# First projections of the two attentions moved into the tail of the stage before, in a one-core decoder kernel

## The chip, the cores and the metric

The kernel runs on one core of a Trainium2 chip. The metric is the time of one execution on the device, in microseconds (us). TensorE (PE) multiplies matrices, VectorE (DVE) and ScalarE (ACT) do elementwise work and reductions, GpSimd (POOL) some elementwise work, and SyncE (SP) issues nearly all DMAs. The engines run their own instruction streams and meet at semaphores.

## The reference

Two layers of a decoder run on x (4 x 512 tokens of 256 features), with a context ctx (4 x 512 of 192 features). Each of six stages is followed by a residual add and a layer norm. In order: a hyena stage (a long convolution by FFT, two rounds of filter and gate, and an output projection), a cross attention with 16 heads of 64, a mixture of experts over tokens, a linear "flow" attention, a cross attention with 4 heads of 64, and a mixture of experts over sequences. The change touches the ends of the first and the fourth stage and the start of the two cross attentions that follow them:

```python
# hyena, per order i: v = _fft_conv(v, h.T); v = v * jnp.swapaxes(splits[i + 1], 1, 2)
return out @ W_out.T                       # hyena's output projection
return out @ Wo.T + bo                     # flow's output projection
# layer norm: (x - m) / jnp.sqrt(v + eps)
q = query @ w_q
kv = context @ w_kv
k, v = jnp.split(kv, 2, axis=-1)
scores = jnp.einsum('bhqd,bhkd->bhqk', q, k) * SCALE
attn = jax.nn.softmax(scores, axis=-1)
out = jnp.einsum('bhqk,bhkd->bhqd', attn, v)
```

Keys and values come from the context alone. Queries come from x after the norm of the stage before.

## The kernel before

The stages are written by hand, each as one function per engine (`hyena_tensor`, `hyena_vector`, `flow_tensor`, ...), and an engine runs its functions one after the other. Nothing reorders them: the order on an engine is the order of the code, and a wait holds back all that stands behind it on its engine.

**Tails.** The hyena stage ends in eight inverse transforms (L581), two per batch, each followed on VectorE by a gate (L717). `project_out` (L474) multiplies a batch of 512 tokens, called a group, with the output weights, in two pairs of tiles; `add_out` (L483) adds the pairs to x on VectorE; `norm_stats` (L404, L407), `norm_root` on GpSimd (L413, L415) and `norm_apply` (L426) do the layer norm; `norm_tensor` (L442) transposes the group on TensorE into PSUM and `feat_pair` (L457) copies it to `x_feat` on ScalarE. The flow stage ends in the same way, without the transforms. Of the four groups the tail finishes two; the third is transposed and the fourth normalised inside the attention.

**Attention.** An attention (n = 1 with 8 pairs of heads, n = 4 with 2 pairs) goes through units u, one for each batch and pair: 32 and 8 of them. For a unit `project` makes k (L755), v (L759) and q (L752) in PSUM bank 5, one after the other. Each is split in a high part, which ScalarE rounds to a short format (`high`, L850 to L856), and a low part, the residual, on VectorE (`low`, L907 to L912). SP then stacks the halves: four DMAs `at_kd<-at_kn` (L367) and four `at_qd<-at_qn` (L372). The scores of a step (L780) need both. A unit has 8 steps, and the projections of the next unit are spread over them; only unit 0 stands before the loop, in the order k, v, transposes of the third group, q. The first scores also wait for all of the attention's weights.

**Memory.** All stages share one region of 42,720 columns. `at_w` holds the projection weights. Those of attention 1 come in two slices: the first (1920 KB) while the hyena stage still runs, the second (1152 KB, L347), with `at_wout` (1024 KB, L360), over `hy_gate2`, which the output projections read. So SP issues the last two when all eight pairs are projected. For attention 4 the slice comes during the flow stage, and `at_wout` (256 KB) after its last projection. `mo_w1` are weights of the expert stage, fetched one slice per unit.

## Time and profile before

| | us |
|---|---|
| three runs, median (lowest, highest) | 1770.5 (1765.46, 1771.06) |
| profiled execution, its own time | 1769.38 |
| its span, first to last instruction | 1767.6 |
| TensorE busy | 1486.3 (84%) |
| VectorE busy | 1052.8 (60%) |
| ScalarE busy | 718.8 (41%) |
| GpSimd busy | 509.2 (29%) |

TensorE's mean granted clock over the span is 0.938 of full speed. A fp32 matmul of the program shows as two in the trace: the eight of an output projection are x16 there. Busy shares are means over stages with different limits, so what follows is read by stage. The last output projection of the hyena stage ends at 229.56 us and that of the flow stage at 1334.70 us.

### The profile page before, as it was taken

Reading aid. Unit: us, or ns where it says so; the run is one execution under the profiler, and the core shown is the slowest. Engines: PE = TensorE matmul, PEld = TensorE weight load, DVE = VectorE, ACT = ScalarE, POOL = GpSimd, SP = SyncE. Lnnn points to the kernel's source line nnn. Section 1 sums busy time; section 2 is a strip of 40 time slices with the busy share of each in tenths; the row PEclk is TensorE's granted clock in tenths of the full one; section 3 lists DMA queues with packets and bytes.
Section 4 is the critical chain, followed back from the end, with each engine's and each line's share of the span. In section 5 each row is a group of like instructions: output and inputs, shape, how many; then the busy total and the mean of one; then the engine's idle time right before and its main releaser. Section 6 shows DMA issues by size and latency. Waiting matters only on the chain.

```text
span 1767.6 us, 21946 instructions
## 1 busy us (share of the span) xinstructions
PE 1486.3 (84%) x6660; PEld 1060.9 (60%) x6661; DVE 1052.8 (60%) x2219; ACT 718.8 (41%) x1463; POOL 509.2 (29%) x476
## 2 busy tenths in 40 slices
PE   7978979999999989999832999649786999399996
PEld 3433746777677767767621666424364776288885
DVE  3577757887878868886730222351846888734432
ACT  1100036777667667766600222123213766243320
POOL 0344323444444434443324222110002444100000
PEclk9999999999999999999955999869889999799998
DMA  9002053443334333433332121320003342132210
GB/s 309 4 1 92 1 146 95 100 118 81 72 73 96 83 73 72 96 84 72 87 148 82 60 65 60 109 73 1 0 18 78 72 92 53 61 142 102 77 62 12
DMA packets 56819, 138.00 MB, mean 78 GB/s; under 512 B 9549, under 2 KB 28365, under 8 KB 53134
## 3 DMA queue, kind: packets, MB, share of 16 engines
q1 hardware_dynamic: 53262, 127.30, 26.1%
q0 software_dynamic: 3456, 9.46, 1.5%
q8 instruction: 51, 0.84, 0.2%
q14 instruction: 50, 0.41, 0.1%
HBM read 56.99 MB, written 16.81 MB: 42 GB/s over the span
## 4 chain that ended last, share of the span: by engine, by line
PE 68%; DVE 16%; issue 5%; DMA 4%; ACT 3%; POOL 2%; SPq 1%; ACTq 0%; DVEq 0%; POOLq 0%
PE psum L1504 6%; PE psum L780 6%; PE psum L824 6%; PE psum L794 5%; PE psum L1492 5%; PE psum L1131 4%; PE psum L755 4%; PE psum L1150 4%; PE psum L813 3%; PE psum L752 3%; PE psum L759 3%; PE psum L1277 3%; DVE hyena_mem L695 2%; DMA at_qd<-at_qn 2%; PE psum L562 2%
## 5 line engine op out<-in xcount | busy, mean ns | idle before, releaser
L391 POOL TENSOR_TENSOR shared_mem<-shared_mem 128x512 f32<-128x512 f32 x320 | 332.9, 1041 | 476.6 <-DVE shared_mem L939 476.6
L872 ACT ACTIVATE shared_mem<-psum,at_negmax 128x512 f32<-128x512 f32 x320 | 220.4, 689 | 189.7 <-DVE at_negmax L930 181.5
L930 DVE TENSOR_REDUCE at_negmax<-psum 128x1 f32<-128x512 f32 x320 | 218.8, 684 | 103.5 <-PE psum L780 102.9
L780 PE MATMUL psum<-at_kd,at_qd 128*128 128x512 f32 x640 | 231.3, 443 | 22.5 <-DMA at_qd<-at_qn 22.2
L879 ACT ACTIVATE at_ph<-psum 128x512 fp32r<-128x512 f32 x320 | 190.5, 595 | 77.0 <-PE psum L824 74.6
L824 PEld LDWEIGHTS psum<-ident,shared_mem 128*128 128x128 f32 x1280 | 157.6, 141 | 98.2 <-issue 85.4
L945 DVE TENSOR_TENSOR at_pl<-psum,at_ph 128x512 fp32r<-128x512 f32 x320 | 214.9, 672 | 2.7 <-ACT at_ph L879 2.7
L824 PE MATMUL psum<-ident,shared_mem 128*128 128x128 f32 x1280 | 193.4, 274 | 3.5 <-DVE at_pl L945 3.2
L413 POOL TENSOR_TENSOR ln_var<-ln_mv,eps_col 128x4 f32<-128x4 f32 x28 | 6.9, 245 | 472.2 <-DVE ln_mv L407 465.6
L794 PE MATMUL psum<-at_ph,at_vd 128*128 128x512 f32 x320 | 128.1, 400 | 5.1 <-DVE at_pl L945 4.9
L794 PE MATMUL psum<-at_pl,at_vd 128*128 128x512 f32 x320 | 126.8, 396 | 0.0
L780 PEld LDWEIGHTS psum<-at_kd,at_qd 128*128 128x128 f32 x640 | 98.7, 194 | 30.8 <-issue 17.3
L1504 PE MATMUL psum<-tail_mem 128*128 128x256 f32 x512 | 111.2, 379 | 0.0
L755 PE MATMUL psum<-shared_mem 128*128 128x512 f32 x160 | 88.9, 641 | 22.4 <-DVE at_vd L912 22.4
L1504 PEld LDWEIGHTS psum<-tail_mem 128*128 128x128 f32 x512 | 97.3, 190 | 13.4
L1492 PE MATMUL psum<-se_xs,se_ws 128*128 128x512 f32 x384 | 93.0, 404 | 9.0 <-DVE se_ws L1579 9.0
L813 PE MATMUL psum<-shared_mem 128*128 128x256 f32 x320 | 83.3, 383 | 17.5 <-ACT x_feat L457 12.7
L759 PEld LDWEIGHTS psum<-shared_mem 128*128 128x128 f32 x640 | 83.2, 191 | 12.9 <-DVE at_kn L910 4.6
L1492 PEld LDWEIGHTS psum<-se_xs,se_ws 128*128 128x128 f32 x384 | 74.0, 193 | 26.5 <-issue 9.1
L759 PE MATMUL psum<-shared_mem 128*128 128x128 f32 x640 | 84.3, 275 | 5.1 <-DVE at_kn L910 3.0
L752 PE MATMUL psum<-x_feat,shared_mem 128*128 128x512 f32 x160 | 82.0, 596 | 2.5 <-DVE at_kn L910 1.4
L1535 ACT ACTIVATE tail_mem<-psum,tail_mem 128x512 f32<-128x512 f32 x64 | 43.8, 689 | 97.0 <-PE psum L1492 97.0
(226 smaller groups left out, 2361.8 us busy)
## 6 DMA issues: line engine op xcount, KB each, us to landing
at_kd<-at_kn SPq DMA_DIRECT2D x160, 256.0 KB, 4.4
at_qd<-at_qn SPq DMA_DIRECT2D x160, 128.0 KB, 2.3
tail_mem<-in_se_w SPq DMA_DIRECT2D x8, 1152.0 KB, 7.2
tail_mem<-in_se_w SPq DMA_DIRECT2D x8, 1028.0 KB, 4.9
sorted_x<-hyena_mem SPq DMA_DIRECT2D x1, 5140.0 KB, 25.2
late_mem<-sorted_x SPq DMA_DIRECT2D x40, 128.5 KB, 2.1
shared_mem<-in_mo_w SPq DMA_DIRECT2D x8, 512.0 KB, 3.8
late_mem<-in_mo_w SPq DMA_DIRECT2D x1, 4096.0 KB, 15.6
```

The costliest lines, as they stand in the source:

```text
L391: gp.tensor_tensor(at_p[:, m % 4, :], at_p[:, m % 4, :], at_rinv[:, m % 16:m % 16 + 1].broadcast_to([P, L]), ALU.mult).then_inc(s("pn"), 1)
L755: mm = pe.matmul(psum[:, 5, :], at_w[:, w0 + pair, 2 + part, :], ctx_feat[:, part, cols], start=part == 0, stop=part == 1)
L759: mm = pe.matmul(psum[:, 5, kt * P:(kt + 1) * P], ctx_feat[:, k, b * L + kt * P:b * L + (kt + 1) * P], at_w[:, w0 + pair, 4 + k, :], start ...
L780: mm = pe.matmul(psum[:, m % 2, :], at_qd[:, u % 2, h, qt * P:(qt + 1) * P], at_kd[:, u % 2, h, part, :], start=part == 0, stop=part == 1)
L794: mm = pe.matmul(psum[:, bank, :], at_vd[:, g // 2 % 2, kt, 2 * h:2 * h + 2, :].rearrange("p a d -> p (a d)"), part[:, h, kt, :], start=n8 ...
L824: mm = pe.transpose(psum[:, 2 + m % 2, kt * P:(kt + 1) * P], at_p[:, m % 4, kt * P:(kt + 1) * P], ident[:, :])
L872: a.activation(at_p[:, m % 4, :], psum[:, m % 2, :], ACT.Exp, bias=at_negmax[:, m % 2:m % 2 + 1], accum_out=at_sum[:, m % 16:m % 16 + 1]). ...
L879: a.activation(at_ph[:, m // 4 % 2, :, qt * P:(qt + 1) * P], psum[:, 2 + m % 2, :].rearrange("p (t q) -> p t q", t=4), ACT.Copy).then_inc( ...
L930: v.tensor_reduce(at_negmax[:, m % 2:m % 2 + 1], psum[:, m % 2, :], AX.X, ALU.max, negate=True).then_inc(s("max"), 1)
L945: v.tensor_tensor(at_pl[p], psum[:, 2 + m % 2, :].rearrange("p (t q) -> p t q", t=4), at_ph[p], ALU.subtract).then_inc(s("pl"), 1)
L1492: mm = pe.matmul(psum[:, ft % 4, :], se_ws[:, step, wp, k * FF1 + ft * P:k * FF1 + (ft + 1) * P], se_xs[:, par, xp, k, :], start=k + wp + ...
L1504: mm = pe.matmul(psum[:, 4 + tt, 0:D], se_h[:, m, ft, tt * P:(tt + 1) * P], se_w2[:, par, m, ft * D:(ft + 1) * D], start=ft == 0, stop=ft ...
```

## The change

`project`, `high` and `low` become functions that the tails can call too. Unit 0 of both attentions is projected in the tail before it. In the hyena stage k comes behind output projection 0, q behind the seventh inverse transform and v ahead of output projection 3. In the flow stage k comes behind output projection 0, q behind output projection 2, and v ahead of output projection 3. The order of unit 0 is now k, q, v as in all other units. On VectorE `norm_apply` moves: in the hyena tail from right behind the statistics to behind the next gate, and in the flow tail from behind the next group's statistics to right behind its own. SP stacks unit 0 before it asks for the later weights, and fetches each `mo_w1` slice one unit later. The split tensors and the spectra get other offsets: q's and k's split tensors now lie behind `hy_sd`, and `at_pl` ahead of them.

```diff
         hy_xs = c(2, 2, 2, 512)
+        hy_sd = c(2, 2, 2, 2, 512)
         hy_a = c(2, 2, 512)
         hy_b = c(2, 2, 512)
         hy_odd = c(2, 512)
-        hy_sd = c(2, 2, 2, 2, 512)
         hy_spec = c(2, 2, 2, 512)
         hy_fwd = c(4, 4, P)
+        hy_win = c(DK, 3 * D)
         hy_inv = c(2, 2, 2, D)
-        hy_win = c(DK, 3 * D)
         hy_wout = c(DK, D)
         hy_end = c.at
...
+        at_pl = split_mem("at_pl", 2, 4, L)
         at_qn = split_mem("at_qn", 2, L)
         at_kn = split_mem("at_kn", 2, L)
+        at_kd = split_mem("at_kd", 2, 2, 2, L)
         at_qd = split_mem("at_qd", 2, 2, L)
-        at_kd = split_mem("at_kd", 2, 2, 2, L)
         at_vd = split_mem("at_vd", 2, 4, 4, DH)
         at_ph = split_mem("at_ph", 2, 4, L)
-        at_pl = split_mem("at_pl", 2, 4, L)
...
+        fl_alloc = c(DK, T)
         fl_qe = c(DK, T)
-        fl_alloc = c(DK, T)
...
-            if n == 1:
-                sp.wait_ge(S["hy", "dft"], 10)
-                weights(0)
-                sp.wait_ge(S["hy", "outmm"], NT // 2)
-                sp.wait_ge(s("w"), o("w") + 16)
-                weights(1)
-            else:
-                sp.wait_ge(S["fl", "turn"], 16)
-                weights(0)
-                sp.wait_ge(S["fl", "outmm"], NT // 2)
-                sp.wait_ge(s("w"), o("w") + 16)
-            sp.dma_start(at_wout[:, 0:pairs, :], I[f"at{n}_wout"]).then_inc(s("w"), 16)
-            for u in range(4 * pairs):
+            def stack(u):
                 slot = u % 2
                 sp.wait_ge(s("kl"), o("kl") + u + 1)
                 for h in range(2):
@@ -371,11 +359,25 @@
                     for part in range(2):
                         sp.dma_start(at_qd[part * DH:(part + 1) * DH, slot, h, :].bitcast(F32),
                                      at_qn[h * DH:(h + 1) * DH, part, :].bitcast(F32)).then_inc(s("qd"), 16)
-                if n == 1 and u == 0:
-                    sp.wait_ge(S["hy", "inv"], 16)
-                    sp.dma_start(mo_wg, I["mo_wg"]).then_inc(S["mo", "w"], 16)
-                if n == 1 and u < E8:
-                    sp.dma_start(mo_w1[:, u], I["mo_w1"][:, u]).then_inc(S["mo", "w"], 16)
+            if n == 1:
+                sp.wait_ge(S["hy", "dft"], 10)
+            else:
+                sp.wait_ge(S["fl", "turn"], 16)
+            weights(0)
+            stack(0)
+            sp.wait_ge(S["hy" if n == 1 else "fl", "outmm"], NT // 2)
+            sp.wait_ge(s("w"), o("w") + 16)
+            if n == 1:
+                weights(1)
+            sp.dma_start(at_wout[:, 0:pairs, :], I[f"at{n}_wout"]).then_inc(s("w"), 16)
+            if n == 1:
+                sp.wait_ge(S["hy", "inv"], 16)
+                sp.dma_start(mo_wg, I["mo_wg"]).then_inc(S["mo", "w"], 16)
+            for u in range(1, 4 * pairs):
+                stack(u)
+                if n == 1 and u <= E8:
+                    sp.dma_start(mo_w1[:, u - 1], I["mo_w1"][:, u - 1]).then_inc(S["mo", "w"], 16)
...
                                 mm.then_inc(s("inv"), 1)
+                                if (half, b2, m) == (1, 1, 0):
+                                    project(pe, 1, 8, "q", 0, range(2))
                             b = 2 * half + b2
                             if b >= 1:
                                 pe.wait_ge(s("gated2"), 2 * b)
                                 project_out(pe, b - 1, hy_gate2, hy_wout, s("outmm"), s("added"))
                             if b >= 2:
                                 norm_tensor(pe, 0, b - 2)
+                            if b == 1:
+                                pe.wait_ge(s("dvex"), 2 * job)
+                                project(pe, 1, 8, "k", 0, range(2))
+            project(pe, 1, 8, "v", 0, range(8))
             pe.wait_ge(s("gated2"), 8)
             project_out(pe, 3, hy_gate2, hy_wout, s("outmm"), s("added"))
...
-            norm_scalar(a, 0, range(2))
+            high(a, 1, "k", 0)
+            norm_scalar(a, 0, range(1))
+            high(a, 1, "q", 0)
+            norm_scalar(a, 0, range(1, 2))
+            high(a, 1, "v", 0)
...
-                        if n == 2:
+                        if n == 1:
                             v.wait_ge(ld_const, ALL_CONST)
+                        if m == 0 and b >= 2:
+                            norm_apply(v, 4 * b - 8, b - 2)
+                        if n == 6:
+                            low(v, 1, "q", 0)
                         if m == 1 and b >= 1:
                             norm_stats(v, 4 * b - 4, 4 * b - 4, lambda v, t: add_out(v, t, s("outmm"), s("added")))
-                            norm_apply(v, 4 * b - 4, b - 1)
+                        if n == 3:
+                            low(v, 1, "k", 0)
+            low(v, 1, "v", 0)
+            norm_apply(v, 8, 2)
             add_out(v, 12, s("outmm"), s("added"))
...
+        def project(pe, n, pairs, what, u, parts):
+            s = lambda k: S["at", k]
+            o = lambda k: at_before(n, k)
+            w0 = 0 if n == 1 else 3
+            b, pair = u // pairs, u % pairs
+            cols = slice(b * L, (b + 1) * L)
+            if parts[0] == 0:
+                if u == 0 and what == "k":
+                    pe.wait_ge(ld_ctx, 16)
+                    pe.wait_ge(s("w"), o("w") + 16)
+                if what == "k":
+                    hold(pe, s("vl"), u, o("vl"))
+                elif what == "q":
+                    pe.wait_ge(s("kl"), o("kl") + u + 1)
+                    pe.wait_ge(S["ln", "feat"], NT * (n - 1) + 4 * b + 4)
+                else:
+                    pe.wait_ge(s("ql"), o("ql") + u + 1)
+            for part in parts:
+                if what == "q":
+                    mm = pe.matmul(psum[:, 5, :], at_w[:, w0 + pair, part, :], x_feat[:, part, cols],
+                                   start=part == 0, stop=part == 1)
+                elif what == "k":
+                    mm = pe.matmul(psum[:, 5, :], at_w[:, w0 + pair, 2 + part, :], ctx_feat[:, part, cols],
+                                   start=part == 0, stop=part == 1)
+                else:
+                    kt, k = part // 2, part % 2
+                    mm = pe.matmul(psum[:, 5, kt * P:(kt + 1) * P],
+                                   ctx_feat[:, k, b * L + kt * P:b * L + (kt + 1) * P], at_w[:, w0 + pair, 4 + k, :],
+                                   start=k == 0, stop=k == 1)
+            if parts[-1] == PARTS[what] - 1:
+                mm.then_inc(s(what), 1)
...
-                        hold(pe, s("vl"), u, o("vl"))
-                        hold(pe, s("ql"), min(u, 1), o("ql"))
-                    elif what == "q":
-                        pe.wait_ge(s("kl" if u else "vl"), o("vl") + u + 1)
-                        pe.wait_ge(S["ln", "feat"], NT * (n - 1) + 4 * b + 4)
-                    else:
-                        pe.wait_ge(s("ql" if u else "kl"), o("kl") + u + 1)
...
-            pe.wait_ge(ld_ctx, 16)
-            project("k", 0, range(2))
-            project("v", 0, range(8))
             norm_tensor(pe, n - 1, 2)
-            project("q", 0, range(2))
             pe.wait_ge(s("w"), o("w") + (48 if n == 1 else 32))
...
-            high("k", 0)
-            high("v", 0)
             norm_scalar(a, n - 1, range(2, 3))
-            high("q", 0)
...
-            for what in "kvq":
-                low(what, 0)
...
             for g in range(4):
+                if g == 3:
+                    project(pe, 4, 2, "v", 0, range(8))
                 project_out(pe, g, fl_v, fl_w[:, 3], s("outmm"), s("added"))
+                if g == 0:
+                    project(pe, 4, 2, "k", 0, range(2))
+                if g == 2:
+                    project(pe, 4, 2, "q", 0, range(2))
                 if 1 <= g < 3:
                     norm_tensor(pe, 3, g - 1)
...
-            norm_scalar(a, 3, range(2))
+            high(a, 4, "k", 0)
+            norm_scalar(a, 3, range(1))
+            high(a, 4, "q", 0)
+            norm_scalar(a, 3, range(1, 2))
+            high(a, 4, "v", 0)
...
-            last = norm_vector(v, 3, lambda v, t: add_out(v, t, s("outmm"), s("added")), range(3))
+            for g in range(3):
+                norm_stats(v, 4 * g, NT * 3 + 4 * g, lambda v, t: add_out(v, t, s("outmm"), s("added")))
+                low(v, 4, "kq"[g // 2], 0) if g != 1 else None
+                norm_apply(v, 4 * g, 4 * 3 + g)
+            low(v, 4, "v", 0)
             add_out(v, 12, s("outmm"), s("added"))
-            last()
```

On SP, at the start of attention 1, this stood before (`at_w` in a wait is the projection weights' semaphore, `hy_outmm` counts projected pairs, `at_kl` and `at_ql` residuals):

```order
L347 DMA shared_mem<-in_at_w 128x3840 [waits hy_dft]
L347 DMA shared_mem<-in_at_w 128x2304 [waits at_w,hy_outmm]
L360 DMA shared_mem<-in_at_wout 128x2048
L367 DMA at_kd<-at_kn 64x1024 [waits at_kl]
L367 DMA at_kd<-at_kn 64x1024 x3
L372 DMA at_qd<-at_qn 64x512 [waits at_ql]
L372 DMA at_qd<-at_qn 64x512 x3
```

and this stands now:

```order
L347 DMA shared_mem<-in_at_w 128x3840 [waits hy_dft]
L355 DMA at_kd<-at_kn 64x1024 [waits at_kl]
L355 DMA at_kd<-at_kn 64x1024 x3
L360 DMA at_qd<-at_qn 64x512 [waits at_ql]
L360 DMA at_qd<-at_qn 64x512 x3
L347 DMA shared_mem<-in_at_w 128x2304 [waits at_w,hy_outmm]
L373 DMA shared_mem<-in_at_wout 128x2048
```

The stacking DMAs are ahead of the second slice; the slice's own wait on the projected pairs is the same.

On TensorE, at the end of the flow stage and the start of attention 4, before (L474 output projection, L442 transposes, L755 k, L759 v, L752 q, L780 scores):

```order
L474 MATMUL psum<-tail_mem 128x256 x16
L442 MATMUL psum<-ident,x_wide 128x128 x8
L474 MATMUL psum<-tail_mem 128x256 x8
L442 MATMUL psum<-ident,x_wide 128x128 x8
L474 MATMUL psum<-tail_mem 128x256 x8
L755 MATMUL psum<-shared_mem 128x512 x2
L759 MATMUL psum<-shared_mem 128x128 x8
L442 MATMUL psum<-ident,x_wide 128x128 x8
L752 MATMUL psum<-x_feat,shared_mem 128x512 x2
L780 MATMUL psum<-at_kd,at_qd 128x512 x2
```

and now (L476 output projection, L444 transposes, L771 k, L768 q, L775 v, L798 scores):

```order
L476 MATMUL psum<-tail_mem 128x256 x8
L771 MATMUL psum<-shared_mem 128x512 x2
L476 MATMUL psum<-tail_mem 128x256 x8
L444 MATMUL psum<-ident,x_wide 128x128 x8
L476 MATMUL psum<-tail_mem 128x256 x8
L768 MATMUL psum<-x_feat,shared_mem 128x512 x2
L444 MATMUL psum<-ident,x_wide 128x128 x8
L775 MATMUL psum<-shared_mem 128x128 x8
L476 MATMUL psum<-tail_mem 128x256 x8
L444 MATMUL psum<-ident,x_wide 128x128 x8
L798 MATMUL psum<-at_kd,at_qd 128x512 x2
```

k, q and v are spread over the tail, and only the transposes of the third group stand between the last output projection and the scores.

On VectorE, in the same place, this stood before (L483 adds, L404 and L407 statistics, L426 applies, L910 to L907 residuals):

```order
L483 TENSOR_TENSOR x_wide<-psum,x_wide 128x2x256 [waits fl_outmm] x2
L404 BN_STATS ln_stat<-x_wide 128x6 [waits fl_added] x4
L407 BN_AGGR ln_mv<-ln_stat 128x2 [waits ln_stat] x4
L426 TENSOR_SCALAR x_wide<-x_wide,ln_mv,ln_rstd 128x256 [waits ln_rstd]
L426 TENSOR_SCALAR x_wide<-x_wide,ln_mv,ln_rstd 128x256 x3
L483 TENSOR_TENSOR x_wide<-psum,x_wide 128x2x256 [waits fl_outmm] x2
L426 TENSOR_SCALAR x_wide<-x_wide,ln_mv,ln_rstd 128x256 [waits ln_rstd,fl_added]
L426 TENSOR_SCALAR x_wide<-x_wide,ln_mv,ln_rstd 128x256 x3
L910 TENSOR_TENSOR at_kn<-psum,at_kn 128x512 [waits at_kh]
L912 TENSOR_TENSOR at_vd<-psum,at_vd 128x4x128 [waits at_vh]
L907 SCALAR_TENSOR_TENSOR at_qn<-psum,at_qn 128x512 [waits at_qh]
```

and now, from group 1's apply on:

```order
L428 TENSOR_SCALAR x_wide<-x_wide,ln_mv,ln_rstd 128x256 [waits ln_rstd]
L428 TENSOR_SCALAR x_wide<-x_wide,ln_mv,ln_rstd 128x256 x3
L485 TENSOR_TENSOR x_wide<-psum,x_wide 128x2x256 [waits fl_outmm] x2
L406 BN_STATS ln_stat<-x_wide 128x6 [waits fl_added] x4
L409 BN_AGGR ln_mv<-ln_stat 128x2 [waits ln_stat] x4
L921 SCALAR_TENSOR_TENSOR at_qn<-psum,at_qn 128x512 [waits at_qh]
L428 TENSOR_SCALAR x_wide<-x_wide,ln_mv,ln_rstd 128x256 [waits ln_rstd]
L428 TENSOR_SCALAR x_wide<-x_wide,ln_mv,ln_rstd 128x256 x3
L926 TENSOR_TENSOR at_vd<-psum,at_vd 128x4x128 [waits at_vh]
L485 TENSOR_TENSOR x_wide<-psum,x_wide 128x2x256 [waits fl_outmm] x2
```

q's residual stands behind the adds and the statistics of the third group.

## Rows read from the trace of the kernel before

**Rows 1.** From the page, part 4: shares of the chain that ended last, by engine.
```profile
PE 68%; DVE 16%; issue 5%; DMA 4%; ACT 3%; POOL 2%; SPq 1%; ACTq 0%; DVEq 0%; POOLq 0%
```

**Rows 2.** Windows: length, busy us (x instructions) of PE, PEld, DVE, ACT, POOL; clock, DMA share, GB/s.
```profile
203.60:214.00 10.40, 10.40 (x51) 9.11 (x50) 5.64 (x16) 0.00 (x0) 1.22 (x2) 1.00 0.01 2
...
229.50:244.90 15.40, 6.68 (x33) 3.86 (x32) 4.10 (x8) 4.06 (x6) 0.00 (x0) 0.93 0.92 260
244.90:250.00 5.10, 5.09 (x9) 2.94 (x10) 2.47 (x7) 1.35 (x3) 0.46 (x1) 0.54 0.16 63
```

**Rows 3.** Chain of waits, 150 to 270 us: start us, us, what.
```profile
213.99 0.87 PE psum L442 x8
...
226.10 3.46 PE psum L474 x16
229.56 1.73 PE psum L755 x4
...
232.82 2.06 PE psum L759 x16
...
236.28 2.00 PE psum L752 x4
...
244.91 1.19 PE psum L780 x2
```

**Rows 4.** DMA issues, 225 to 262 us: tile, queue, count, KB each, us to landing.
```profile
shared_mem<-in_at_w SPq DMA_DIRECT2D x1, 1152.0 KB, 5.1
shared_mem<-in_at_wout SPq DMA_DIRECT2D x1, 1024.0 KB, 8.7
```

**Rows 5.** DMA issues, 130 to 200 us.
```profile
shared_mem<-in_ctx_feat SPq DMA_DIRECT2D x1, 2048.0 KB, 7.9
shared_mem<-in_at_w SPq DMA_DIRECT2D x1, 1920.0 KB, 7.2
```

**Rows 6.** Timeline, DVE in 195 to 290 us: start us, us, what, [idle before <-releaser].
```profile
214.64 1.39 DVE L404 BATCH_NORM_STATS2 ln_stat<-x_wide 128x6 f32<-128x256 f32 x4
...
215.95 0.36 DVE L407 BATCH_NORM_AGGREGATE ln_mv<-ln_stat 128x2 f32<-128x6 f32 x4
...
217.72 1.38 DVE L426 TENSOR_SCALAR x_wide<-x_wide,ln_mv,ln_rstd 128x256 f32<-128x256 f32 x4 [1.41 <-POOL ln_rstd L415]
```

**Rows 7.** Chain of waits, 1290 to 1360 us.
```profile
1310.89 7.19 PE psum L474 x32
...
1318.11 0.69 DVE x_wide L483
...
1320.74 1.76 PE psum L442 x8
1322.51 4.67 PE psum L474 x16
...
1329.93 1.31 PE psum L442 x8
1331.24 3.46 PE psum L474 x16
...
1349.03 1.19 PE psum L780 x2
```

**Rows 8.** Windows around the start of attention 4.
```profile
1320.70:1327.20 6.50, 6.42 (x24) 5.01 (x24) 1.65 (x4) 1.19 (x2) 1.10 (x2) 0.74 0.00 0
...
1349.00:1354.00 5.00, 4.83 (x10) 2.58 (x10) 2.58 (x8) 1.48 (x5) 0.58 (x1) 0.69 0.00 0
```

**Rows 9.** DMA issues, 1300 to 1352 us.
```profile
shared_mem<-in_at_wout SPq DMA_DIRECT2D x1, 256.0 KB, 2.6
```

**Rows 10.** Timeline, DVE in 150 to 195 us.
```profile
183.16 1.22 DVE L674 TENSOR_TENSOR hyena_mem<-psum,hyena_mem 128x1024 f32<-128x1024 f32 x1
...
193.20 1.22 DVE L700 TENSOR_TENSOR hyena_mem<-hyena_mem 128x1024 f32<-128x1024 f32 x1
```

**Rows 11.** From the page, part 5: one group of instructions.
```profile
L945 DVE TENSOR_TENSOR at_pl<-psum,at_ph 128x512 fp32r<-128x512 f32 x320 | 214.9, 672 | 2.7 <-ACT at_ph L879 2.7
```

More of the change, by code:

```diff
@@ L817, in attention_tensor @@
                     what, parts = PROJECT[st % 8]
-                    project(what, st // 8 + 1, parts)
+                    project(pe, n, pairs, what, st // 8 + 1, parts)
                 if 3 <= st < 8 * U + 3:
@@ L932, in attention_vector @@
                 if st // 8 + 1 < U and st % 8 in (2, 5):
-                    low({2: "k", 5: "q"}[st % 8], st // 8 + 1)
+                    low(v, n, {2: "k", 5: "q"}[st % 8], st // 8 + 1)
                 if 1 <= st < 8 * U + 1:
```

74 lines of the change are left out of this document (28 added, 46 removed).

## The prediction

> **What bounds the kernel now.** I read the shares of the chain first: TensorE has 68% of it, so time is won by making its idle stretches smaller or by giving it less to do [rows 1]. Next I cut the span by windows around the two places that the change touches. At the end of the long convolution TensorE is busy in all of 203.60 to 214.00 us, and the same engine is busy only 6.68 of the 15.4 us that follow the last output projection, at 229.50 to 244.90 [rows 2]. The chain says what fills that stretch: a ladder. The key projection (229.56), its copy on ScalarE, its residual on VectorE, then values (232.82), then queries (236.28), then the DMAs that stack the halves of q, and only at 244.91 the first scores [rows 3]. The same ladder stands before attention 4: the last output projection starts at 1331.24 and takes 3.46, so it ends at 1334.70, and the first scores start at 1349.03 [rows 7]. The two ladders are 244.91 - 229.56 = 15.35 us and 14.33 us. That is all the change can win there; the rest of the kernel has the same instructions in the same order.
>
> **Work that moves.** Nothing is removed: 12 matmuls of the program, 3 ScalarE copies and 3 VectorE residuals per attention move ahead, and 8 stacking DMAs with them. TensorE's part is 1.73 (k) + 2.06 (v) + 2.00 (q) = 5.79 us [rows 3]. It isn't hidden: in the tail TensorE has no gap to put it in [rows 2]. So the last output projection ends 5.79 us later than now, if nothing stalls. ScalarE's copies, and VectorE's 0.69 us per residual (the row of an operation of the same 128x512 size) [rows 7], lie beside TensorE's work.
>
> **Attention 1, does anything stall in the tail?** k goes behind output projection 0, whose bank and weights are long free. q goes behind the seventh inverse transform; it waits for k's residual, by then long done, and for features of group 0, copied during that transform. v goes behind the transposes of group 1 and waits for q's residual, which has a whole inverse transform and output projection of time. VectorE now applies a group's normalisation one gate later, so it doesn't stand through GpSimd's root (an idle of 1.41 us today) [rows 6]; TensorE needs those tiles only after one more inverse transform and an output projection. I take no stall.
>
> **Attention 1, what is late next.** SP's rows show it: the second slice of the attention's weights and the output weights still wait for all eight output projections (they overwrite hy_gate2), and TensorE's first scores still wait for them (at_w). Today these two transfers, 1152 and 1024 KB, land 5.1 and 8.7 us after issue [rows 4], under cover of the ladder. The cover goes. What does the wait cost? Below: 7.2 us, since 1920 KB alone takes that [rows 5]. Above: 9.1 us, today's 8.7 with the 0.4 by which the second is issued later, though stacking DMAs (4 x 256 KB) now share the engines with it and won't afterwards. 2048 KB alone takes 7.9 [rows 5]; I take 8.0 for the pair, nearest to that row. The Trainium skill (DMA: Bandwidth & Descriptors, Anatomy of one DMA) gives 2.0 us and bytes over 436 GB/s, for another issue path, which is an estimate of 7.1 us; for the 2048 KB it would say 6.8 where the row says 7.9, so the measurement decides, and by the rule attention 1 would win 0.9 us more.
> So the last output projection ends at 229.56 + 5.79 = 235.35, the weights land at 243.35 + 0.1, and the first scores start at 243.45 instead of 244.91: **1.5 us** won of 15.35 (0.4 to 2.3 by the bounds). In the meantime TensorE has only the transposes of group 2 and idles some 7 us. Today it leaves its wait near its lower level of 1.2 GHz (0.54 granted over 244.90 to 250.00) [rows 2]; it will do so again, no gain.
>
> **Attention 4.** Here the tail does have gaps: after output projections 0 and 1 (1310.89 + 7.19 = 1318.08) TensorE stands until 1320.74 for VectorE, and again from 1327.18 to 1329.93 [rows 7]. The first of them also cost clock: 0.74 granted over the next 6.5 us [rows 8], eight transposes 1.76 against 0.87 and a projection 4.67 against 3.46 [rows 3, 7]. Step by step, each output projection at 3.46:
> - projection 0 to 1314.5, k to 1316.3, projection 1 to 1319.8. VectorE starts the first statistics at about 1315.3, k's residual falls into GpSimd's root, and applying begins 3.1 us after the statistics (214.64 to 217.72) [rows 6], at 1318.4. So the transposes go at 1319.8 with no wait: to 1320.7. Clock stays.
> - projection 2 to 1324.2, q to 1325.9, transposes of group 1 to 1326.8.
> - v waits for q's residual. VectorE has applied group 0 by 1319.8 (1.38 for four tiles), adds twice to 1321.2, applies group 1 from 1324.3 to 1325.7, adds twice to 1327.1, needs 1.7 for statistics and aggregates and 0.69 for the residual [rows 6, 7]: 1329.5. So TensorE idles 2.7 us, a new wait, which takes the place of the two that go. Behind it stand v, projection 3, the output weights and the scores. Then v to 1331.5, projection 3 to 1335.0.
> - Clock: the row with an idle of 2.66 us lost (1.76 - 0.87) + (4.67 - 3.46) = 2.1 us, the other with 2.75 lost 1.31 - 0.87 = 0.4 [rows 3, 7]. I take 1.3: projection 3 ends at 1336.3.
> - The output weights, 256 KB, land 2.6 us after issue [rows 9]: scores at 1336.3 + 0.1 + 2.6 = 1339.0 instead of 1349.03. **10.0 us** won; 9.2 at 2.1 of clock, 10.9 at 0.4.
> The first 5 us of attention 4 run at 0.69 granted today [rows 8]; behind an idle of about 2 us that may be less bad, worth at most 0.31 x 5 = 1.6 us. I take nothing.
> The Trainium skill (TensorE: Matmul & The Clock Gate, The HAM clock gate) says that the default is throttled and that activity releases it. By that rule the new 2.7 us stall speaks against the change, as priced here from the rows, and a TensorE fed without gaps up to that point speaks for it.
>
> **Layout and SP's queue.** The new addresses change no shape. mo_w1's slices go one unit later on SP; the gate that needs them stands some 35 steps behind the last. Priced at nothing: 128x1024 operations on different tensors of the region take 1.22 us alike today [rows 10].
>
> **Sum.** The profiled execution took 1769.4 us (span 1767.6), 1.1 below the median of three, 1770.5. 1769.4 - 1.5 - 10.0 = 1757.9; from the median 1759.0. Forecast 1758. Its own range is 1754.5 to 1761: bounds of the two stages (0.4 to 2.3, and 9.2 to 10.9 + 1.6 = 12.5) from either base.
>
> **Rivals.**
> - *The ladder of attention 1 is won in full:* the weights are in time after all. Scores right behind the transposes, 235.35 + 0.9 = 236.3: 8.6 instead of 1.5, total 1750.8. For: TensorE's work allows it. Against: no transfer of this size has a row under 5 us [rows 4, 5], and the wait stands in TensorE's row. 5 in 100.
> - *Cold clock:* the stalls leave TensorE at 1.2 GHz for v, projection 3 and transposes in attention 4 (another 2.06 + 3.46 + 0.87 = 6.4 less the 1.3 counted), and q or v in the first tail stalls long enough for one such loss (2.1). Total 1757.9 + 5.1 + 2.1, about 1765 at worst, 1763 with only the first. For: 0.74 after a short idle. Against: only some idles cost it. 17 in 100.
> - *Given back later:* a granted clock that comes out 0.5% lower over the span, on the chain's 68% [rows 1], costs 0.005 x 0.68 x 1767.6 = 6 us. For: the three runs of before differ by 5.6 us. Then 1764 to 1770, no change that can be told. 11 in 100.
> - *Slower, by the layout:* at_ph, at_pl and at_vd stand at new offsets, and 320 steps of attention read and write them. If the residual of at_pl, 672 ns [rows 11], and the work in step with it took 10% more, 320 x 67 ns = 21 us is added: 1779. It decides from 36 ns a step, where 320 of them eat the 11.5 us. Against: in [rows 10] two operations on different tensors of the region last the same. 5 in 100.
> The forecast has 62 in 100.
>
> **How the numbers follow.** Beyond 0.3% of the median, 5.3 us, this kernel's measurement can tell a difference: faster is below 1765.2. Forecast, full ladder and cold clock are there: 0.84. Same holds the third rival: 0.11. Slower 0.05. The range that leaves at most 2 in 10 out reaches down past the full ladder's upper side and up to the cold clock: 1751 to 1765.
>
> **What would show it.** In the changed trace: the first scores of attention 1 wait some 7 us for the output weights, with that DMA issued right at the end of the last output projection; those of attention 4 start about 28 us after its first output projection instead of 38; TensorE idles before v there, on q's residual; no idle before the first two groups of transposes. I am wrong if the scores of attention 1 follow their transposes at once, if k, q or v have an idle in front of them in the first tail, or if L945's counterpart is no longer at 672 ns.

## The result and the profile after

The changed kernel took 1755.11 us (median of four runs, 1749.98 to 1756.53), the kernel before 1770.17 (four runs on the same chip, 1765.46 to 1771.06). The ratio is 0.9915, with a 95% interval of 0.9888 to 0.9942: some 15 us faster, between 10 and 20. The profiled execution took 1755.32 us, against 1769.38 before: 14.06 less.

From the page of the changed kernel: its span, the busy line, the shares of the chain (part 4), and of the costliest groups the scores and the residual of `at_pl` (busy us, mean ns of one, idle before):

```profile
span 1753.5 us, 21907 instructions
PE 1484.7 (85%) x6660; PEld 1059.7 (60%) x6661; DVE 1052.6 (60%) x2219; ACT 718.5 (41%) x1463; POOL 509.9 (29%) x476
...
PE 70%; DVE 16%; issue 5%; DMA 3%; ACT 3%; POOL 2%; SPq 0%; ACTq 0%; DVEq 0%; POOLq 0%
...
L798 PE MATMUL psum<-at_kd,at_qd 128*128 128x512 f32 x640 | 231.2, 443 | 11.8 <-DMA shared_mem<-in_at_wout 8.8
...
L964 DVE TENSOR_TENSOR at_pl<-psum,at_ph 128x512 fp32r<-128x512 f32 x320 | 214.9, 672 | 2.7 <-ACT at_ph L897 2.6
```

TensorE does the same work (1484.7 us against 1486.3), so what went is idle time: its share of the chain rises from 68% [rows 1] to 70%, while its busy time stays. The residual of `at_pl` takes 672 ns as before [rows 11]. The scores' group names a new releaser: 8.8 of its 11.8 us of idle wait for the output weights.

**The end of the hyena stage.** The chain of waits of the changed kernel, 190 to 270 us (start us, us, what):

```profile
196.24 5.41 PE psum L583 x16
201.64 3.45 PE psum L476 x16
205.10 1.72 PE psum L771 x4
...
221.50 1.72 PE psum L768 x4
...
231.00 1.79 PE psum L775 x16
232.79 3.47 PE psum L476 x16
236.27 0.33 SPq L347
236.65 7.38 DMA shared_mem<-in_at_wout
244.07 1.22 PE psum L798 x2
```

k (L771), q (L768) and v (L775) stand in a tail in which TensorE has no gap; they add 1.72 + 1.72 + 1.79 = 5.23 us. The last output projection ends at 236.26 and the first scores wait until 244.07 for the output weights. The first line is a surprise: this group of inverse transforms (the fourth of the eight) took 5.41 us; in the kernel before it took 3.72. The two transfers in the DMA issues of the changed kernel, 225 to 250 us:

```profile
shared_mem<-in_at_w SPq DMA_DIRECT2D x1, 1152.0 KB, 5.3
shared_mem<-in_at_wout SPq DMA_DIRECT2D x1, 1024.0 KB, 7.4
```

**The end of the flow stage.** The chain of the changed kernel, 1295 to 1345 us:

```profile
1306.66 3.73 PE psum L476 x16
1310.42 0.69 DVE x_wide L485
...
1321.06 1.20 DVE x_wide L485 x2
...
1323.85 0.59 DVE at_qn L921
1324.48 2.05 PE psum L775 x16
1326.53 3.47 PE psum L476 x16
1330.02 2.68 DMA shared_mem<-in_at_wout
...
1332.74 0.77 PE psum L798 x2
```

From the first output projection to the first scores it is 1332.74 - 1306.66 = 26.08 us; before it was 1349.03 - 1310.89 = 38.14 [rows 7]. So 12.06 us are won here. From 1310.42 to 1324.44 the chain runs on VectorE and GpSimd without a break, ending in q's residual. TensorE's timeline of the changed kernel in 1316 to 1335 us (start, us, engine and line, in brackets the idle before and its releaser) shows what that leaves of the old waits:

```profile
1321.43 1.04 PE L444 MATMUL psum<-ident,x_wide 128*128 128x128 f32 x8
...
1324.48 2.05 PE L775 MATMUL psum<-shared_mem 128*128 128x128 f32 x16 [2.01 <-DVE at_qn L921]
...
1332.74 0.77 PE L798 MATMUL psum<-at_kd,at_qd 128*128 128x512 f32 x2 [1.88 <-DMA shared_mem<-in_at_wout]
```

No idle stands ahead of the transposes (L444) any more; the two new ones are ahead of v and of the scores. In this execution both attentions still start at a low clock, as windows of the changed kernel show (length, busy us of PE, PEld, DVE, ACT, POOL, granted clock, DMA share, GB/s):

```profile
244.00:249.10 5.10, 5.03 (x9) 2.86 (x10) 2.39 (x7) 1.27 (x3) 0.37 (x1) 0.53 0.00 0
284.00:289.00 5.00, 4.40 (x20) 2.69 (x19) 4.82 (x10) 2.78 (x6) 1.29 (x2) 1.00 0.14 54
1326.00:1332.00 6.00, 4.86 (x29) 4.16 (x28) 2.71 (x5) 1.68 (x3) 0.00 (x0) 1.00 0.45 114
1332.50:1337.50 5.00, 4.76 (x10) 2.84 (x11) 2.47 (x7) 2.06 (x5) 1.04 (x1) 0.67 0.00 0
```

**Where the two traces part elsewhere.** I followed the lead of the changed kernel over the same instruction in both traces. It is 0.84 us at the first scores of attention 1, 3.87 at 299 us, 4.23 at flow's first output projection, 16.29 at the first scores of attention 4, 15.84 late in attention 4, 13.49 at its last residual add, and 14.06 at the end. Two steps lie far from the two tails: +3.0 us before 299 us, and -2.35 at the end of attention 4.

The first is in the kernel before. From its waits of 276 to 290 us, from what its trace says of the tile `at_qd` in 278 to 290 us, and from its windows:

```profile
PE psum L780 <- DMA at_qd<-at_qn: 2.2, 1, 2.2
```
```profile
DMA to landing us min/median/max: 2.2/2.3/4.6
```
```profile
285.00:290.00 5.00, 3.70 (x9) 2.24 (x10) 3.68 (x7) 1.67 (x4) 1.04 (x1) 0.72 0.11 44
```

One of the four stacking DMAs of q took 4.6 us to land where the others took 2.3. The scores stood 2.2 us for it, and the stretch behind that ran at 0.72 of the clock. The same tile in the changed kernel:

```profile
DMA to landing us min/median/max: 2.2/2.3/2.4
```

There it waits for nothing, and the window 284 to 289 us above has clock 1.00. The second step is clock. The chain of the changed kernel at the end of attention 4 (L831 is the attention's output projection, L444 transposes), and of the kernel before at the same instructions:

```profile
1501.98 2.06 PE psum L831 x4
...
1504.81 1.13 PE psum L444 x4
...
1506.76 2.06 PE psum L831 x4
```
```profile
1519.70 0.67 PE psum L442 x4
...
1521.20 1.12 PE psum L813 x4
```

Twice 2.06 - 1.12 and once 1.13 - 0.67 are 2.34 us. The same work was done at the lower of TensorE's two levels (1.2 instead of 2.4 GHz).

### The profile page after: what moved, and what is told of

Read it like the earlier page. It is cut to its first block, busy times and chain, and to the rows that moved or that the text cites. A ratio compares the mean times of both kernels' runs of the same rounds, so it can differ in the third digit from the quotient of the medians.

```text
span 1753.5 us, 21907 instructions
## 1 busy us (share of the span) xinstructions
PE 1484.7 (85%) x6660; PEld 1059.7 (60%) x6661; DVE 1052.6 (60%) x2219; ACT 718.5 (41%) x1463; POOL 509.9 (29%) x476
## 4 chain that ended last, share of the span: by engine, by line
PE 70%; DVE 16%; issue 5%; DMA 3%; ACT 3%; POOL 2%; SPq 0%; ACTq 0%; DVEq 0%; POOLq 0%
PE psum L842 7%; PE psum L1536 6%; PE psum L798 6%; PE psum L812 6%; PE psum L1524 5%; PE psum L1150 4%; PE psum L771 4%; PE psum L1169 4%; PE psum L831 4%; PE psum L775 4%; PE psum L768 3%; PE psum L1296 3%; DVE hyena_mem L707 3%; PE psum L564 2%; POOL sorted_x L1095 2%
## 5 line engine op out<-in xcount | busy, mean ns | idle before, releaser
L798 PE MATMUL psum<-at_kd,at_qd 128*128 128x512 f32 x640 | 231.2, 443 | 11.8 <-DMA shared_mem<-in_at_wout 8.8
L798 PEld LDWEIGHTS psum<-at_kd,at_qd 128*128 128x128 f32 x640 | 98.7, 194 | 18.0 <-DMA shared_mem<-in_at_wout 9.3
L771 PE MATMUL psum<-shared_mem 128*128 128x512 f32 x160 | 88.5, 638 | 24.7 <-DVE at_vd L926 24.5
L831 PE MATMUL psum<-shared_mem 128*128 128x256 f32 x320 | 85.2, 389 | 17.5 <-ACT x_feat L459 12.7
L775 PEld LDWEIGHTS psum<-shared_mem 128*128 128x128 f32 x640 | 83.2, 191 | 10.5 <-DVE at_qn L921 5.2
L775 PE MATMUL psum<-shared_mem 128*128 128x128 f32 x640 | 84.2, 275 | 4.1 <-DVE at_qn L921 4.1
L768 PE MATMUL psum<-x_feat,shared_mem 128*128 128x512 f32 x160 | 81.8, 595 | 1.8 <-DVE at_kn L924 1.8
```

The costliest lines, as they stand in the source:

```text
L771: mm = pe.matmul(psum[:, 5, :], at_w[:, w0 + pair, 2 + part, :], ctx_feat[:, part, cols], start=part == 0, stop=part == 1)
L775: mm = pe.matmul(psum[:, 5, kt * P:(kt + 1) * P], ctx_feat[:, k, b * L + kt * P:b * L + (kt + 1) * P], at_w[:, w0 + pair, 4 + k, :], start ...
L798: mm = pe.matmul(psum[:, m % 2, :], at_qd[:, u % 2, h, qt * P:(qt + 1) * P], at_kd[:, u % 2, h, part, :], start=part == 0, stop=part == 1)
```

## The experiments

My theory was that of the prediction: the gain is the ladder's, attention 1 keeps most of its ladder as a wait for weights, attention 4 has nearly all of it. The rivals: the hyena part earns more than the stage shows (the 3.0 us inside attention 1 are its), and the layout earns or costs something of its own. The first four kernels ran beside 19 runs of the kernel before (median 1767.27), the last four beside 19 others (median 1764.95). Ratios are to those. Each kernel has one profiled execution, and the us of a stage are read from it.

### The hyena tail alone, and the flow tail alone

Both keep the new layout. One has the old order in the flow stage and attention 4, the other in the hyena stage and attention 1, in all engines and in SP's queue (only the `mo_w1` slices stay one unit later in both). A part of the edit, in TensorE's code of attention n (`EARLY` is (1,) in the first kernel and (4,) in the second):

```diff
+            if n not in EARLY:
+                project(pe, n, pairs, "k", 0, range(2))
+                project(pe, n, pairs, "v", 0, range(8))
             norm_tensor(pe, n - 1, 2)
+            if n not in EARLY:
+                project(pe, n, pairs, "q", 0, range(2))
```

> Only the hyena tail and attention 1 are as in the change; the flow tail and attention 4 are as before. Theory (the ladder before attention 1 was cover for the weights, so little is won there): from the fourth inverse transform to the first scores of attention 1 about 47.8 us against 48.45 before, with 7 to 8 us of waiting for the output weights; the whole kernel 1766 to 1770 us, and what goes beyond 1 us has its place in stretches where the same instructions run at another granted clock. Rival (moving this unit is worth 4 us by itself, since the changed kernel was 3.9 us ahead at the first residual adds of attention 1): 1766 us, with the 3 us around 287 us there again.

> Only the flow tail and attention 4 are as in the change; the hyena tail and attention 1 are as before. Theory (this half carries nearly the whole gain): from the first output projection of the flow stage to the first scores of attention 4 about 26 us against 38.1 before, the whole kernel 1757 to 1760 us. Rival (each half wins about the same, 7 us): 1763 us.

Hyena alone: 1764.81 us (ten runs), ratio 0.9986 [0.9975, 0.9996]: 2.5 us won. Flow alone: 1752.17 us (four runs), ratio 0.9927 [0.9904, 0.9951]: 12.9 us won. Both times lie below what was expected (1766 to 1770, and 1757 to 1760); that the kernel before took 1767.27 beside them and not 1770 accounts for the first and for about half of the second. Together the halves won 15.4, and the whole change measured 0.0085 x 1770 = 15.0: the parts add up, as far as the intervals tell (they are 4 us wide for the first half and 8 for the second). The first kernel's chain between 190 and 260 us:

```profile
230.72 1.79 PE psum L781 x16
...
236.37 7.42 DMA shared_mem<-in_at_wout
```

That is the same wait as in the changed kernel, and its first scores start at 243.83. In the second kernel flow's first output projection and the first scores of attention 4 are 26.02 us apart (26.08 with the whole change). The rival on the 3.0 us falls: the hyena-only kernel, which has that part of the change, waits at the same place as the kernel before (one `at_qd` DMA lands after 4.4 us, 2.0 us of wait), and the flow-only kernel, which lacks it, doesn't (2.3 us).

### The layout alone

The kernel before with the new offsets. No instruction is moved.

```diff
+        hy_sd = c(2, 2, 2, 2, 512)
         hy_a = c(2, 2, 512)
...
+        at_pl = split_mem("at_pl", 2, 4, L)
         at_qn = split_mem("at_qn", 2, L)
```

> The kernel before with the new offsets of the split tensors, the spectra and fl_alloc, and no instruction moved. Theory (the layout costs and wins nothing): 1770 us, the residual of at_pl 672 ns, the 128x1024 operations 1.22 us. Rival (some of the gain is the layout's): below 1766 us, with a group of VectorE or ScalarE shorter in the mean by 10 ns or more.

1766.53 us (ten runs), ratio 1.0001 [0.9992, 1.0011]: nothing, to within 2 us. The residual of `at_pl` is 672 ns here too. Its profile is the control that the two traces above lacked. Two rows of its chain, and a row of TensorE's timeline, 283 to 291 us:

```profile
196.01 5.41 PE psum L581 x16
...
245.12 1.19 PE psum L780 x2
```
```profile
283.74 0.72 PE L780 MATMUL psum<-at_kd,at_qd 128*128 128x512 f32 x2
```

With the code of before, the inverse transforms take 5.41 us here as in the changed kernel, and the scores at 283.74 stand for no DMA. So neither belongs to the moved instructions. Over all ten traces of this case the transforms took 5.41 in four and 3.72 in six, a late `at_qd` in that place is in two, and the last output projections of attention 4 took 2.06 in four. The first two differ from execution to execution: each is there and is missing with one and the same order of the tail and the attention. Where the transforms took 5.41, TensorE's idle ahead of them was 2.81 to 2.92 us; where they took 3.72, it was 2.36 to 2.62. For the third it is less clear: the four are among the six kernels in which the flow tail is changed, none among the four in which it isn't, while two with the changed tail are without it. The instructions there are the same in all ten.

One thing does go with the layout. q's stacking DMAs ahead of attention 1, in the kernel before and in this one (what the traces say of `at_qd` in 228 to 246 us):

```profile
DMA to landing us min/median/max: 3.3/3.4/3.5
```
```profile
DMA to landing us min/median/max: 2.3/2.4/2.5
```

All five kernels with the old hyena tail wait for these DMAs. From output projection 0 to the first scores the three with the old layout took 44.44 to 44.73 us (landing in 3.1 to 3.5), the two with the new one 43.71 and 43.72 (2.3 to 2.8). Up to 1 us there may be the layout's, which the interval of this run allows; five traces don't show that it is.

Longer stretches differ more. From the first scores of attention 1 to flow's first output projection, where TensorE's and VectorE's instructions come in one and the same order, it is 1065.98 us in the kernel before, 1061.36 here and 1059.51 in the kernel of the section on VectorE below.

### The weights waited for later

If the wait for the weights is the cost that replaced the ladder, and the scores don't read them, the wait can go behind: the changed kernel with TensorE's wait moved from ahead of the first scores to step 19, ahead of the first output projection of the attention, which is the first reader of `at_wout`. The second slice of `at_w` is read later still, from unit 5 on. The edit is in both attentions.

```diff
-            pe.wait_ge(s("w"), o("w") + (48 if n == 1 else 32))
...
+                    if st == 19:
+                        pe.wait_ge(s("w"), o("w") + (48 if n == 1 else 32))
```

> The changed kernel, but TensorE waits for the second slice and the output weights of an attention only ahead of the first projection that reads the output weights (step 19), not ahead of the first scores. Theory (the transfer of 2176 KB is what the scores of attention 1 wait for and nothing else is late): the scores follow the transposes, some 0.9 us after the last output projection instead of 7.8, TensorE stays at full clock there (worth up to 2.4 us more), attention 4 wins 1.9, and the kernel takes 1744 to 1748 us. Rival (the wait only moves: the weights then share the DMA engines with the stacking DMAs of unit 1, which come late): scores early but the first scores of unit 1 late, less than 4 us won, 1751 us or more.

1739.39 us (four runs, 1738.34 to 1740.82), ratio 0.9848 [0.9832, 0.9865]. TensorE's timeline, 228 to 243 us:

```profile
235.09 1.04 PE L444 MATMUL psum<-ident,x_wide 128*128 128x128 f32 x8
235.88 0.70 PE L797 MATMUL psum<-at_kd,at_qd 128*128 128x512 f32 x2
```

and its window of the first steps:

```profile
235.20:240.00 4.80, 4.52 (x20) 2.68 (x19) 3.46 (x9) 4.17 (x8) 0.74 (x1) 1.00 0.78 266
```

The scores start right behind the transposes, though the two transfers still take 5.1 and 7.8 us: they now land beside work. Without the idle the clock stays at 1.00, where the changed kernel had 0.53; so from output projection 0 to the first q in the loop (L768) it is 241.15 - 200.65 = 40.50 us against 251.06 - 201.64 = 49.42: 8.9 us won, 7.2 of them before the first scores and 1.7 of clock behind. From flow's first output projection to the first scores of attention 4 it is 23.95 us instead of 26.08, 2.1 won. That makes 11.0; the ratios say 0.9915 - 0.9848 = 0.0067, 11.8 us, and the interval of the first alone reaches 5 us to either side. The kernel is faster than the 1744 to 1748 expected.

From the first scores of attention 4 to the first q in its loop it is 1.6 us less too (4.83 against 6.43), at full clock. But this is not shown to be the late wait's: the flow-only kernel has the same wait for the output weights (1.83 us of idle, against 1.88 in the changed kernel), and its attention 4 starts at full clock all the same:

```profile
1333.80:1338.80 5.00, 4.17 (x13) 2.16 (x13) 3.97 (x11) 2.82 (x7) 1.04 (x1) 1.00 0.00 0
```

In attention 1 the traces agree: the same stretch took 6.99 and 6.96 us in the two kernels with the wait (changed, hyena-only) and 5.26 or 5.27 in the three with the late wait.

### The same late wait without the change

The kernel before with the wait at step 19, otherwise untouched.

> The kernel before, with only the wait for the output weights moved from the first scores to step 19. Theory (in the kernel before the ladder of projections hides the transfer, which lands 6 us ahead of the first scores): nothing won, ratio 1.000 within 0.002, first scores of attention 1 about 15.4 us after the last output projection. Rival (the wait costs by itself, in both kernels): 5 us or more won.

1764.97 us (ten runs), ratio 0.9998 [0.9988, 1.0008]: nothing. TensorE's timeline, 225 to 262 us:

```profile
244.92 1.22 PE L779 MATMUL psum<-at_kd,at_qd 128*128 128x512 f32 x2 [6.35 <-DMA at_qd<-at_qn]
```

The first scores start where they did (244.92, before 244.91), since there the stacking of q ends last. This is the cover that the prediction spoke of, shown from the other side: in the kernel before the weights cost nothing because the ladder is longer than their transfer (issued at 229.96 and 8.7 us on the way, they land some 6 us ahead of the scores); in the changed one the ladder is gone and the weights are the wait.

### VectorE's part of the flow tail alone

The kernel before with one edit: a group is normalised right behind its own statistics.

```diff
-            last = norm_vector(v, 3, lambda v, t: add_out(v, t, s("outmm"), s("added")), range(3))
+            for g in range(3):
+                norm_stats(v, 4 * g, NT * 3 + 4 * g, lambda v, t: add_out(v, t, s("outmm"), s("added")))
+                norm_apply(v, 4 * g, 4 * 3 + g)
             add_out(v, 12, s("outmm"), s("added"))
-            last()
```

> The kernel before, with only VectorE's order in the flow tail changed: each group's normalisation is applied right behind its own statistics. Theory (part of what the flow half won comes from TensorE's two idles of 2.7 us in that tail and the clock behind them, and this order alone shortens them): from the first output projection to its last one's end 23.8 us before, about 20.5 here, 3 us won; the ladder behind it stays 14.3 us. Rival (the gaps close only because k, q and v fill them): less than 1 us won, idles of 2.7 us still there.

1761.39 us (ten runs), ratio 0.9985 [0.9976, 0.9995]: 2.6 us (0.9 to 4.2). TensorE's timeline, 1303 to 1340 us:

```profile
1312.46 1.41 PE L442 MATMUL psum<-ident,x_wide 128*128 128x128 f32 x8 [0.73 <-DVE x_wide L426]
1314.03 3.72 PE L474 MATMUL psum<-tail_mem 128*128 128x256 f32 x16 [0.16 <-DVE x_wide L483]
1318.13 1.31 PE L442 MATMUL psum<-ident,x_wide 128*128 128x128 f32 x8 [0.38 <-DVE x_wide L426]
...
1337.69 1.19 PE L780 MATMUL psum<-at_kd,at_qd 128*128 128x512 f32 x2 [5.72 <-DMA at_qd<-at_qn]
```

The idles of 2.66 and 2.75 us [rows 7] shrink to 0.73 and 0.38, and with them goes the loss of clock: the third output projection takes 3.72 instead of 4.67. The loss before was no accident of one trace: in the four kernels with the old flow tail (before, hyena-only, layout-only, before with the late wait) that projection took 4.52 to 4.70 us; the idle ahead was 2.67 by the timeline each time. Behind the second idle (2.76 or 2.77) the fourth took 3.46 in three of them and 5.14 in the hyena-only kernel, whose stage is 39.70 us for that reason. From the first output projection to the first scores it is 33.13 us, 5.0 less than before; the expectation had put it at 3. So of the 12.06 us in the flow stage 5.0 are VectorE's order, taken first, and 33.13 - 26.08 = 7.05 the projections themselves, which then replace the ladder. The time of the whole kernel doesn't show 5.0 us: its interval ends at 4.2. Part of the difference may be the end of attention 4, where its profiled execution lost 2.3 us (L813 took 2.06 twice); whether the other executions lost it too isn't known.

### Behind the late wait: what else ends last before attention 4

Two edits of the late-weights kernel aim at the 2.0 us that v waits for q's residual. The first puts, on VectorE in the flow tail, that residual ahead of the third group's statistics:

```diff
+                if g == 2:
+                    ...                       # the two adds of the group
+                    low(v, 4, "q", 0)
+                    norm_stats(v, 8, NT * 3 + 8, lambda v, t: v.wait_ge(s("added"), t // 2 + 1))
```

> The changed kernel with the late wait for the weights, and in the flow tail q's residual ahead of the statistics of the third group. Theory (TensorE's idle of 2.0 us ahead of v is the residual's place behind those statistics, 1.7 us): the idle falls to some 0.4 us, and 1.6 us are won against the kernel with the late wait alone, 1738 us. Rival (the first scores then wait for the group's transposes or stacking DMAs instead): under 0.5 us won.

The second leaves that residual, and puts v behind the last output projection:

```diff
-                if g == 3:
-                    project(pe, 4, 2, "v", 0, range(8))
                 project_out(pe, g, fl_v, fl_w[:, 3], s("outmm"), s("added"))
+                if g == 3:
+                    project(pe, 4, 2, "v", 0, range(8))
```

> The changed kernel with the late wait for the weights, and in the flow tail v behind the last output projection, where q's residual is long done. Theory (the same idle goes, but q's stacking DMAs, which landed 1.3 us ahead of the first scores with the late wait alone, are next): 1.3 us won against the late wait alone, with the first scores waiting for at_qd, 1738 us. Rival (the idle is only moved behind the last output projection): nothing won.

The earlier residual: 1736.22 us (four runs, 1734.76 to 1736.81), ratio 0.9836 [0.982, 0.9852]. v last: 1738.74 (four runs, 1737.77 to 1738.84), ratio 0.9851 [0.9835, 0.9868]. TensorE's timeline of the first, 1304 to 1320 us:

```profile
1311.87 2.05 PE L775 MATMUL psum<-shared_mem 128*128 128x128 f32 x16 [0.54 <-DVE at_qn L922]
...
1318.00 0.71 PE L797 MATMUL psum<-at_kd,at_qd 128*128 128x512 f32 x2
```

and of the second:

```profile
1312.80 1.95 PE L775 MATMUL psum<-shared_mem 128*128 128x128 f32 x16
...
1317.22 0.73 PE L797 MATMUL psum<-at_kd,at_qd 128*128 128x512 f32 x2 [1.60 <-DMA at_qd<-at_qn]
```

The first takes 1.46 of the 2.0 us away (22.49 us between first output projection and scores, 23.95 before). The second only moves the idle: nothing waits ahead of v, but q's stacking DMAs, which leave when the residual is done, are not under v's cover any more, and the scores wait 1.60 us for them (23.53 us). It was expected to win 1.3 and won 0.4 in the stage. In time, neither is told from the late wait alone: the intervals of 0.9836 and 0.9851 overlap with that of 0.9848, so the 1.46 us are the stage's, read from one trace. The four runs of the second lie above those of the first by 2.5 us in the median, more than the stage says (1.0); its profiled execution has the low clock at the end of attention 4 (2.06 us twice), the first's has not. The first kernel has the lowest time of all: some 14 us below the changed one by the ratios (0.9915 - 0.9836 of 1767), give or take 5.

## Why the prediction held where it did, and where it missed

The time came out inside the range, 2.9 us below the forecast of 1758. The change won some 15 us where 11.5 were forecast, and the two stages account for 12.06 + 2.3 (or 1.3) of them. By its steps:

- **Attention 1, no stall in the tail:** as forecast. The projections cost 5.23 us and not 5.79. The prediction took v and q from rows that stand behind idle stretches (2.06 and 2.00 [rows 3]); behind a busy TensorE they take 1.79 and 1.72. (In attention 4 it did use 1.7 for q.)
- **Attention 1, the new wait:** as forecast in kind and place, and 7.8 us (236.27 to 244.07) where 8.1 was priced. The late-weights kernel shows that it was all that stood there. The Trainium skill (DMA: Bandwidth & Descriptors, Anatomy of one DMA) would make the two transfers an estimate of 7.1 us, for another issue path; they landed 7.4 us after the second's issue, 7.8 in the late-weights kernel. For 256 KB it would say 2.6, and the row says 2.7, so there the trace agrees.
- **Attention 1, the term:** 1.5 us were forecast. From output projection 0 to the first scores the traces have 244.91 - 200.18 = 44.73 us before and 42.43 after: 2.3 won, or 1.3 against the layout-only kernel (43.71), which has the shorter landing of q's stacking DMAs. The lead in the profiled executions is 0.84, since the transforms ahead ran 1.7 us slower, by the difference between executions shown above. Hyena alone gave 2.5 us in time (0.7 to 4.4).
- **Attention 4, the term:** 10.0 us were forecast and 12.06 came, and this is the step that was mis-sized. The expected idle ahead of v is there, but 2.0 us and not 2.7: two adds take 1.20 in the row where the prediction summed 1.4, twice in the chain, statistics and aggregates 1.59 where it took 1.7, and the residual 0.59 where it took 0.69. The clock, priced at 1.3 for that idle, cost nothing: behind it output projection 3 took 3.47 and the window 1326 to 1332 shows 1.00. The two idles that priced it were longer (2.66 and 2.75) and the first cost far more than the second; the idle of 2.0 lay below both, and the prediction held on to their mean. Its opening also says that the two ladders (15.35 and 14.33 us) are all that can be won; 5.0 of the 12.06 us were won outside the ladder, in the tail's two idles, which its own steps for attention 4 did count.
- **The clock at the start of the attentions:** unchanged in the changed kernel's trace, as taken (0.53 after 0.54 [rows 2]; 0.67 after 0.69 [rows 8]). But the prediction wrote "no gain" without asking what it costs: in attention 1 1.7 us, which the late-weights kernel gave back. For attention 4 the prediction's "at most 1.6" came true in the flow-only kernel, which starts it at 1.00, and not in the changed one. The Trainium skill (TensorE: Matmul & The Clock Gate, The HAM clock gate) says that throttled is the default and activity releases it, and in attention 1 the pair of windows, 0.53 behind 6.95 us of idle and 1.00 behind none, agrees. In attention 4 idles of nearly the same length, 1.88 and 1.83 us, have 0.67 behind the one and 1.00 behind the other.
- **Layout and SP's queue at nothing:** as forecast, to within 2 us; the layout alone is 1.0001 [0.9992, 1.0011], and the residual of `at_pl` stays at 672 ns. The slower rival falls with it.
- **"The rest of the kernel has the same instructions in the same order":** true of the instructions, not of the two executions. The base, 1769.38, held a late DMA with some 3 us behind it, and the changed one's held 1.7 + 2.35 us of low clock that the base's had not. These nearly cancel, so that the difference of the two profiled executions, 14.06, comes close to the 15 us of the runs; that is luck. In the order of the program the lead comes as 0.22 ahead of the tail, -1.69 in the transforms, +2.30 up to the first scores of attention 1, +3.03 and +0.36 behind them, +12.06 in the flow tail up to the first scores of attention 4, -0.45 and -2.35 in attention 4, and +0.57 at the end: 14.05. The rival "given back later" came true in the profile in a small way (2.35 us).

What stays open: why one of the stacking DMAs lands 2 us late in two traces of ten, whether the 1 us that q's stacking DMAs land earlier ahead of attention 1 is the layout's, what decides which stretch falls to the lower clock level, and whether the changed flow tail makes the low clock at the end of attention 4 more likely. No run here tells.

## What to carry to other kernels

When work moves away from a stretch, write down every wait that ended under its cover, and ask which is the first reader of what is waited for: here 7.2 of the 15.35 us of attention 1's ladder came back, with 1.7 of clock behind them, only once the wait for weights was put at their reader, and that edit alone, without the move, was worth nothing. When an operand moves behind another engine's chain (q's residual behind a group's statistics), look at the order within that engine before changing one's own: putting the released step first won 1.46 us in the stage, moving the consumer back 0.4, as most of the idle moved with it. And in this kernel two profiled executions differ by 2 to 3 us at single places that no edit touched, and by up to 6.5 over a stretch of 1060 us; take a stage's gain between two instructions close around it, put a control beside it whose instructions didn't move, and look in a third trace whether what you put down to the edit is there without it.

## What was new about the hardware

- The same instructions ran at different clock levels in different executions: the fourth inverse transform of the tail in 5.41 or 3.72 us, the last output projections of attention 4 in 2.06 or 1.12, with the same instructions around them. The transforms were slow in the four traces with 2.81 to 2.92 us of idle ahead of them, and fast in the six with 2.36 to 2.62; ahead of the output projections the idle was 0.84 us either way.
- An idle of 2.0 us ahead of v cost TensorE no clock in the changed, the flow-only and the late-weights kernel (3.47, 3.47 and 3.46 us for the projection behind v), while the kernel before lost some 2.1 us behind one of 2.66. The start of attention 4 ran at 0.67 behind an idle of 1.88 us in the changed kernel and at 1.00 behind 1.83 in the flow-only one.
- A stacking DMA of 128 KB that lands in 2.3 us took 4.6 and 4.4 us in two executions, and each time the wait of 2.0 to 2.2 us was followed by a stretch at 0.70 to 0.72 of the clock. From the first scores of attention 1 to its first output projection those two executions took 49.88 and 49.66 us, the changed kernel 46.85: some 3 us more, where the wait is 2. The executions without the late landing lie apart themselves, from 45.34 to 48.10.
